# Head sums inverted once and spread by TensorE, with several pieces of work moved, in a transformer kernel on one core

**Trace summary.** One profiled execution on the slowest core, in us unless ns is written; L12 is line 12 of the kernel. 1 busy time (PEld: TensorE's weight loads), 2 busy tenths in 40 slices (PEclk: granted clock), 3 DMA queues, 4 the chain that ended last, 5 costly groups with the idle time before them and its releaser, 6 DMA issues.

```text
span 2457.2 us, 38274 instructions
## 1 busy us (share of the span) xinstructions
PE 2027.2 (82%) x13466; PEld 1601.4 (65%) x13466; DVE 1398.3 (57%) x3917; ACT 1204.0 (49%) x2574; POOL 647.6 (26%) x664
## 2 busy tenths in 40 slices
PE   3877872588788788998899899989998999789884
PEld 2666552476557556876787678667866876666763
DVE  4776626453556675566656665756584365355522
ACT  3665313444446456555645654665464546245421
POOL 3111003323130133234223332332243133022052
PEclk9899875799899999999999999999999999899987
DMA  7100000112211322322132213223222312312121
GB/s 237 50 1 1 2 0 0 32 43 63 59 46 43 74 53 62 86 56 57 57 92 63 67 50 80 70 57 72 65 63 65 90 52 65 84 41 56 37 64 47
DMA packets 228943, 141.24 MB, mean 57 GB/s; under 512 B 116489, under 2 KB 206732, under 8 KB 228754
## 3 DMA queue, kind: packets, MB, share of 16 engines
q1 hardware_dynamic: 174320, 85.60, 14.3%
q0 software_dynamic: 16960, 34.74, 4.9%
q10 hardware_dynamic: 37474, 18.46, 2.7%
HBM read 82.48 MB, written 57.16 MB: 57 GB/s over the span
## 4 chain that ended last, share of the span: by engine, by line
PE 53%; DVE 21%; ACT 13%; issue 6%; DMA 4%; POOL 2%; SPq 2%; ACTq 0%; POOLq 0%; DVEq 0%
PE PS L908 15%; PE PS L876 9%; PE PS L1207 4%; PE PS L1170 3%; PE PS L1188 3%; PE PS L1193 3%; DVE AR L1085 2%; ACT AR L362 2%; PE PS L1446 2%; ACT AR L1141 2%; DVE xnT L1269 2%; DVE small L332 2%; DVE AR L795 2%; PE PS L911 2%; ACT xn L362 1%
## 5 line engine op out<-in xcount | busy, mean ns | idle before, releaser
L908 PE MATMUL PS<-AR,W 128*128 128x256 f32 x2560 | 637.6, 396 | 31.4 <-DVE AR L795 16.2
L795 DVE TENSOR_TENSOR AR<-AR,PS 128x512 f32<-128x512 f32 (+1 forms) x384 | 228.6, 597 | 616.4 <-ACT AR L837 496.2
L908 PEld LDWEIGHTS PS<-AR,W 128*128 128x128 f32 x2560 | 486.5, 199 | 99.7 <-DVE AR L797 18.5
L837 ACT ACTIVATE AR<-PS 128x512 f32<-128x512 f32 (+1 forms) x384 | 200.9, 525 | 540.4 <-PE PS L908 415.2
L1141 ACT ACTIVATE AR<-PS 128x512 f32<-128x512 f32 x512 | 303.6, 600 | 227.8 <-PE PS L1193 222.4
L1085 DVE TENSOR_REDUCE AR<-PS 128x2 f32<-128x512 f32 x512 | 335.1, 688 | 134.1 <-PE PS L1170 130.1
L876 PE MATMUL PS<-AR,WO 128*128 128x256 f32 (+1 forms) x1536 | 356.9, 382 | 0.0
L876 PEld LDWEIGHTS PS<-AR,WO 128*128 128x128 f32 (+1 forms) x1536 | 295.0, 193 | 42.5
L1170 PE MATMUL PS<-AR 128*128 128x256 bf16 x1024 | 202.4, 284 | 42.1 <-DVE AR L1085 26.0
L743 POOL DMA_INDIRECT AR<-YE,gidx1c x128 | 129.0, 1008 | 381.8 <-issue 278.8
L743 POOL DMA_INDIRECT AR<-YE,gidx x128 | 128.6, 1005 | 346.8 <-ACT AR L1141 303.3
(11 more groups left out here) (357 smaller groups left out, 2717.7 us busy)
## 6 DMA issues: line engine op xcount, KB each, us to landing
AR<-XE SPq DMA_DIRECT2D x128, 128.0 KB, 2.2
YE<-AR ACTq DMA_DIRECT2D x128, 128.0 KB
AR<-QD SPq DMA_DIRECT2D x384, 32.0 KB
QD<-AR SPq DMA_DIRECT2D x8, 768.0 KB, 5.2
AR<-KD SPq DMA_DIRECT2D x64, 96.0 KB
W<-in_L_ffn_w_kernel_dram SPq DMA_DIRECT2D x2, 2560.0 KB, 13.4
OD<-AR SPq DMA_DIRECT2D x128, 36.0 KB
X<-in_L_attn_dense_dram SPq DMA_DIRECT2D x8, 512.0 KB, 4.2
```

What stands on the lines that cost most here:

```text
L795: ins = dve.tensor_tensor(hf[:, cols], gl[i % 2][:, cols], H[:, 2 * (i % 2) + 1, cols], ALU.mult)
L908: mm = pe.matmul(H[:, b0, b * CAP:(b + 1) * CAP], w0[:, e, hb * P:(hb + 1) * P], xeT[e % 2], start=True, stop=True)
```

**Old kernel.**

| | before |
|---|---|
| time, median of 3 | 2450.24 us (2449.69 to 2452.5) |
| the profiled execution | 2459.05 us, span 2457.2 us |
| mean granted TensorE clock | 0.932 |
| TensorE busy | 2027.2 us, 82% |
| TensorE busy from 950 to 1050 us | 94.42 us |
| VectorE busy | 1398.3 us, 57% |
| ScalarE busy | 1204.0 us, 49% |
| GpSimd busy | 647.6 us, 26% |

**Task.**

```python
x = x + 0.5 * _L0_ffn_ref(_layernorm(x), L0_ffn_rhs)
x = x + _L0_attn_ref(_layernorm(x), ...)        # Nystrom attention, edge gate
x = x + 0.5 * _L0_ffn_ref(_layernorm(x), L0_ffn_rhs)
x = x + 0.5 * _L1_ffn_ref(_layernorm(x), ...)   # 8 experts
x = x + _L1_attn_ref(_layernorm(x), ...)
x = x + 0.5 * _L1_ffn_ref(_layernorm(x), ...)   # the same 8 experts

def _L0_attn_ref(...):            # landmarks, pseudo-inverse, and the edges:
    contrib = adj_vals * data[adj_rows, adj_cols]
    A_raw = jax.ops.segment_sum(contrib, adj_rows, num_segments=n)
    alpha = jax.nn.softmax(A_raw)
    ...
def _L0_ffn_ref(lhs, rhs):
    q_lhs = jnp.clip(jnp.round(lhs / lhs_scale), -INT8_MAX, INT8_MAX).astype(jnp.int8)
    q_rhs = jnp.clip(jnp.round(rhs / rhs_scale), -INT8_MAX, INT8_MAX).astype(jnp.int8)
    ...
def _L1_attn_ref(x, wq, bq, wu, bu):      # HEADS = 16, 8 dims a head
    q = jnp.einsum('bse,oe->bso', x, wq) + bq
    qh = q.reshape(HEADS, b, s, hd)
    kh = qh
    vh = qh
    scores = jnp.einsum('hbqd,hbkd->hbqk', qh, kh) * scale
    attn = jax.nn.softmax(scores, axis=-1)
    out = jnp.einsum('hbqk,hbkd->hbqd', attn, vh)
    out = out.reshape(b, s, emb)
    return jnp.einsum('bse,oe->bso', out, wu) + bu
def _L1_ffn_ref(inputs, router_w, w0_kernel, w1_kernel, wo_kernel):
    # top-2 routing, capacity 256, then per expert (gelu(x w0) * (x w1)) wo, and the weighted sum
```

**Change tried.** The head sums come from OD as 128 rows of 128 numbers instead of eight copies of 16x1024, VectorE inverts them once, and TensorE multiplies a 0/1 matrix (`heads`, made by GpSimd) with them so that each inverse stands in its eight dims' rows in PSUM; VectorE multiplies the sums by that in two halves, each projected and added in turn, in slots 6 to 9 of the experts' stage. With it go these moves: the layer norm "e" of a round starts in the attention's last slots; rounds -1 and 0 give their experts to one call, without a break between them; the clearing of KA and QA moves behind the first scatter on GpSimd; in the edge stage ScalarE's squares are made one step ahead with three buffers, the quantised product uses two PSUM banks, fewer zero matmuls are issued and the order on three engines differs.

```diff
@@ -404,6 +405,9 @@
         FIRST_Q = (tmp, SIDE, qT, qI)
         ROUND_Q = (tmp2, SIDE2, qT2, qI2)
 
+        def product_bank(where, h):
+            return PS[:, 0, :] if where is FIRST_Q and h == 1 else where[1]
+
         def q_dve(dve, n, g, l, rows, where):
             tmp, side, qT, qI = where
             ch = Chain(dve, S["q_ch"], n * Q_CH)
...
@@ -428,9 +432,10 @@
                 dve.wait_ge(S["q_mm"], 2 * n + h + 1)
                 for t in range(HT):
                     u = h * HT + t
-                    ch.step(dve.scalar_tensor_tensor(tmp[:, u, :], side_tiles(side)[:, t, :], qscale[:, u:u + 1],
-                                                     RS[:, :], ALU.mult, ALU.mult))
-                ch.wait()
+                    ch.step(dve.scalar_tensor_tensor(tmp[:, u, :], side_tiles(product_bank(where, h))[:, t, :],
+                                                     qscale[:, u:u + 1], RS[:, :], ALU.mult, ALU.mult))
+                if h == 1 or where is ROUND_Q:
+                    ch.wait()
                 if h == 0:
                     dve.nop().then_inc(S["q_half"], 1)
                 else:
...
             def product(h):
                 if h == 0:
                     pe.wait_ge(S["q_qT"], n + 1)
-                else:
+                elif where is ROUND_Q:
                     pe.wait_ge(S["q_half"], n + 1)
                 for t in range(HT):
                     u = h * HT + t
-                    mm = pe.matmul(side[:, t * P:(t + 1) * P], qT[:, u * P:(u + 1) * P], qrhs[:, :],
+                    mm = pe.matmul(product_bank(where, h)[:, t * P:(t + 1) * P], qT[:, u * P:(u + 1) * P], qrhs[:, :],
                                    start=True, stop=True)
                 mm.then_inc(S["q_mm"], 1)
 
...
@@ -1143,6 +1148,7 @@
                     out(i // 16 if i % 16 > 4 else i // 16 - 1, (i // 4 - 1) % 4)
                 if li == 5 and c + 1 < NPC:
                     turned(c + 1)
+            beside(NS)
             if n is not None:
                 out(NC - 1, 3)
 
...
@@ -1253,22 +1259,26 @@
 
         nf = tmp[:, :, :].rearrange("p a b -> p (a b)")
 
+        sums, shares = xnT[:, 0:P], xnT[:, P:2 * P]
+        nf_half = [nf[:, h * HT * P:(h + 1) * HT * P] for h in range(2)]
+
         def atail_sp(sp, n):
             for k in range(2):
                 sp.wait_ge(S["a_od%d" % k], 32 * NC * (n + 1))
+            for u in range(TG):
+                sp.dma_start(sums[u * AH:(u + 1) * AH, :], OD[AD, :, u * P:(u + 1) * P]).then_inc(S["a_den"], 16)
             sp.dma_start(nf, OD[0:AD].rearrange("d g t -> (d g) t")).then_inc(S["a_num"], 16)
-            for d in range(AD):
-                sp.dma_start(xnT[d * AH:(d + 1) * AH, :], OD[AD]).then_inc(S["a_num"], 16)
 
         def atail_dve(dve, n, g, ch):
-            def divide(q):
-
-                sl = slice(q * 256, (q + 1) * 256)
-                if q == 0:
-                    dve.wait_ge(S["a_num"], 16 * 9 * (n + 1))
-                dve.reciprocal(xnT[:, sl], xnT[:, sl]).then_inc(S["a_rc"], 1)
-                dve.wait_ge(S["a_rc"], 4 * n + q + 1)
-                dve.tensor_tensor(nf[:, sl], nf[:, sl], xnT[:, sl], ALU.mult).then_inc(S["a_on"], 1)
+            def invert():
+                dve.wait_ge(S["a_den"], 16 * TG * (n + 1))
+                dve.reciprocal(shares, sums).then_inc(S["a_rc"], 1)
+
+            def share(h):
+                if h == 0:
+                    dve.wait_ge(S["a_num"], 16 * (n + 1))
+                dve.wait_ge(S["a_sp"], 4 * n + 2 * h + 2)
+                dve.tensor_tensor(nf_half[h], nf_half[h], SIDE, ALU.mult).then_inc(S["a_on"], 1)
 
             def bias():
                 xg = X[:, bass.ds(g * TG, TG), :]
@@ -1284,20 +1294,36 @@
                     dve.wait_ge(S["a_add"], 2 * n + 2)
                     dve.nop().then_inc(S["x_done"], 1)
 
-            return [lambda q=q: divide(q) for q in range(4)] + [lambda: add(0), lambda: add(1), bias]
+            return invert, lambda: share(0), lambda: add(0), lambda: share(1), lambda: add(1), bias
 
         def atail_pe(pe, n):
+            def spread(h):
+                if n == 0 and h == 0:
+                    pe.wait_ge(S["a_heads"], P // 32)
+                if h == 0:
+                    pe.wait_ge(S["a_rc"], n + 1)
+                else:
+                    pe.wait_ge(S["a_add"], 2 * n + 1)
+                for t in range(HT):
+                    u = h * HT + t
+                    j, odd = divmod(u, 2)
+                    rows = slice(32 * j, 32 * (j + 1))
+                    if t == 2:
+                        mm.then_inc(S["a_sp"], 1)
+                        pe.wait_ge(S["a_sp"], 4 * n + 2 * h + 1)
+                    mm = pe.matmul(SIDE[:, t * P:(t + 1) * P], heads[rows, odd * P:(odd + 1) * P], shares[rows, :],
+                                   start=True, stop=True, tile_position=(32 * j, 0))
+                mm.then_inc(S["a_sp"], 1)
+
             def half(h):
-                pe.wait_ge(S["a_on"], 4 * n + 2 * h + 2)
-                if h == 1:
-                    pe.wait_ge(S["a_add"], 2 * n + 1)
+                pe.wait_ge(S["a_on"], 2 * n + h + 1)
                 for t in range(HT):
                     u = h * HT + t
                     mm = pe.matmul(SIDE[:, t * P:(t + 1) * P], nf[:, u * P:(u + 1) * P], wuT[:, :],
                                    start=True, stop=True)
                 mm.then_inc(S["a_y"], 1)
 
-            return lambda: half(0), lambda: half(1)
+            return lambda: spread(0), lambda: half(0), lambda: spread(1), lambda: half(1)
 
         def hold(eng, sem, v):
...
@@ -1423,7 +1449,7 @@
             for u in range(2):
                 pe.matmul(H[:, u, 0:SEQ], zrow[:, 0:P], zrow, start=True, stop=False)
 
-        LULL = {1: 2, 2: 2, 8: 6, 10: 4}
+        LULL = {2: 2, 8: 4, 10: 2}
         TAKEN = (0, 2, 4, 6, 7, 8, 10, 12, 13, 14)
 
         def ones_made(g, j):
@@ -1721,17 +1747,24 @@
 
         def edges_act(act, g, lo, hi):
 
-            for j in range(lo, hi):
-                if j not in TAKEN:
-                    continue
-                q, n = j % DEEP, ones_made(g, j)
-                if n > 2:
-                    act.wait_ge(S["ed_a"], n - 2)
-                act.activation(apart[n % 2], iota, ACT.Square,
+            mine = [j for j in range(lo, hi) if j in TAKEN]
+
+            def square(j):
+                n = ones_made(g, j)
+                if n > 3:
+                    act.wait_ge(S["ed_a"], n - 3)
+                act.activation(apart[n % 3], iota, ACT.Square,
                                bias=nerf[:, bass.ds(EG * g + j, 1)]).then_inc(S["ed_sq"], 1)
+
+            for j in mine[:1]:
+                square(j)
+            for j, follows in zip(mine, mine[1:] + [None]):
+                n = ones_made(g, j)
+                if follows is not None:
+                    square(follows)
                 act.wait_ge(S["ed_mm"], EG * g + j + 1)
                 act.wait_ge(S["ed_sq"], n)
-                act.activation(ER[:, q, :], apart[n % 2], ACT.Relu, bias=one_c[:, 0:1],
+                act.activation(ER[:, j % DEEP, :], apart[n % 3], ACT.Relu, bias=one_c[:, 0:1],
                                scale=-1.0).then_inc(S["ed_a"], 1)
 
         def b_dve(dve):
...
@@ -1954,6 +1987,10 @@
         FILL = (-1, 0)
         SOON_SCORES = (20, 20, 21, 21, 22, 22, 22, 23, 23, 23)
 
+        def run_of(R):
+
+            return max(R.i, 0)
...
                 return b
 
             def one(R):
+                if R.i == 0:
+                    return
                 n = R.g(-1) if R.has(-1) else None
                 ch = None if n is None else Chain(dve, S["a_ch"], n * A_CH + 5)
                 b = Beside()
...
@@ -2059,25 +2098,30 @@
                           *zip((40, 42, 44, 46), combine_dve(dve, 1, R.g(-3), R.run(SUMS, "c1"))))
                 if r1_beside(R) == "attention":
                     b.put(*r1(R))
+                if R.i > 0 and R.has(2):
+                    le = ln_dve(dve, L_MAIN + R.norm("e", 2), R.g(2))
+                    b.put((58, le[0]), (61, le[1]))
                 attend_dve(dve, n, ch, b)
 
-                if R.i in FILL:
-                    experts_dve(dve, R.after().heavy("m0", 0), fill(R))
+                if R.i == -1:
+                    for N in (R, R.after()):
+                        experts_dve(dve, N.after().heavy("m0", 0), fill(N))
                     return
 
                 b = Beside()
                 if R.has(-1):
                     ta = atail_dve(dve, n, n, ch)
-                    b.put((2, ta[6]), *zip((13, 13, 14, 14, 16, 18) if turned_last(R) else (4, 4, 5, 5, 7, 9), ta))
+                    b.put((2, ta[5]), *zip((13, 14, 16, 17, 19) if turned_last(R) else (4, 6, 7, 8, 9), ta))
...
-                    le = [lambda: None] * 3 if ge == 0 else ln_dve(dve, L_MAIN + R.norm("e", 2), ge)
                     lq_ = ln_dve(dve, L_MAIN + R.norm("q", 2), ge)
```

(103 more changed lines are left out.)

**Outcome.** New time over old: 1.0203, so slower.

| | before | after |
|---|---|---|
| time, median of 6 | 2447.95 us | 2496.78 us (2492.37 to 2502.08) |
| ratio | | 1.0203, 95% interval 1.0188 to 1.0218 |
| span of the profiled execution | 2457.2 us | 2495.7 us |
| mean granted TensorE clock | 0.932 | 0.927 |
| TensorE, VectorE busy | 2027.2, 1398.3 us | 2046.2, 1355.1 us |

The account below looks back on a forecast made before the run. The prediction took TensorE to bound all three stages, busy 94% of the steady part, so only its idle stretches could be won. Terms of 18 + 4 + 8 + 9 = 39 us off 2450 gave 2411 us, range 2388 to 2438.

Parts of the forecast that it names:

- The largest item is the division: Division after each attention: VectorE's 8.8 us a group become 2.3; TensorE gains 18 us over 8 rounds, plus 4 in row waits.
- Part from the layer norm that now moves: TensorE's waits at L795 and L797, about 4 us a round, come partly from the layer norm moving into the attention's last slots.
- Joining the two filling stages removes a drain and a refill: Two filling expert stages: joining them removes the 6.6 us wait for XE and some waits beside it, counted as 8 us.
- Perhaps 9 us: Edge stage, TensorE waiting 51.9 us for ScalarE: squares one ahead, a second product bank and fewer zero matmuls give 9 us.
- The clearing memsets as hidden: Clearing memsets that move on GpSimd: taken as hidden, with no term in the sum.
- The strongest way to the other side: TensorE stalls at four new VectorE hand-overs, some 3 us more a round, and the edge stage loses rhythm: 2460 us; slower 0.05.

**Why the prediction was wrong: the price lay in two lines of the schedule, not in the division.**

The prediction said 2411 us (2388 to 2438), faster with a chance of 0.90. The kernel took 2496.8 us against 2448.0, ratio 1.0203 (1.0188 to 1.0218).

**The step that failed.** The sum's largest term, 22 us off for the division, was mis-sized: measured, the division brought 9.1. And the sum has no term at all for two changed slot numbers that the same diff holds, which cost 50.4 and 43.6 us; each of them alone outweighs the 39 us that the whole sum promised.

**The main cause.** Two moves that look like trifles made TensorE wait once or more a round. First, VectorE's steps of the quantised product went one slot later (18 to 19, and the others to 21, 22 and 23), and ScalarE's layer norm ahead of it too, while TensorE's steps stayed in slots 20, 21 and 22; and the attention's query images were in VectorE's slot 19 already. These lines of the diff stand among those left out above:

```diff
-(14, lq_[1]), (15, lq_[2]), (18, qq[0]), (20, qq[1]), (21, qq[2]), (22, qq[3]))    # VectorE
+(14, lq_[1]), (17, lq_[2]), (19, qq[0]), (21, qq[1]), (22, qq[2]), (23, qq[3]))
```

With these slots alone put back, the changed kernel took 2446.4 us, 50.4 less; made alone in the kernel before, the move cost 43 us (2492.4 against 2449.0). Second, SyncE's loads for the division went ahead of expert 2's rows. With them alone put back behind those rows the kernel took 2453.2 us, 43.6 less. With both put back it took 2407.1 us, ratio 0.9837 (0.9808 to 0.9866) to before.

**The first move, in detail.** Each engine takes its pieces in program order. In a full round of the changed kernel TensorE reached slot 20's turn of the quantised rows while VectorE was still quantising in slot 19 and stood there 3.4 us; behind it VectorE made the images before it came back to the experts' products, 7.1 us in a row; the next steps, in equal slots on both engines, cost another 2.5 us; and in slot 18 TensorE waited 2.0 us for ScalarE, whose layer norm had moved too. Slots 16 to 23 went from 23.0 to 33.1 us in the mean of the four full rounds, those that carry every piece. When TensorE's steps were moved one slot later as well, 25.5 of the 50.4 us came back (2471.3 us): that half is the lost distance between TensorE and VectorE. Of the other half that kernel's trace shows two parts. TensorE waited 3.0 us in each full round for an expert's product that VectorE made behind quantising and images, 12.1 us in all, and for ScalarE's copy it waited 21.2 us where it waits 10.2 with the slots put back. In the round whose images stand in another slot only 1.7 of the 10.9 us stayed. No run took the images or ScalarE's norm out alone, so the split of this half rests on the trace.

**The second move, in detail.** The loads wait until the attention's last stores have landed and then take 4.0 us to issue (3.57 for eight small ones, 0.42 for the large one). Expert 2's rows were queued behind them and left 6.0 us later than before, counted from the attention's last stores. TensorE waited for them in six rounds: 3.6 and 3.7 us in two of the full ones, where its own products ahead ran slower, and 6.5 to 7.3 us in the rest. The Trainium skill's "DMA: Bandwidth & Descriptors", section "Anatomy of one DMA — SWDGE (gpsimd) path", written for DMAs that GpSimd issues, says that DMA engines do not wait on semaphores and that such a wait happens on the issuing sequencer before dispatch. SyncE's queue in this trace agrees: nothing behind the wait leaves before it is over.

**The clock made both dearer.** Windows of one round of the changed kernel (from:to, length, busy us of TensorE, its weight loads, VectorE, ScalarE and GpSimd, then TensorE's granted clock, the DMA share and GB/s):

```profile
1158.00:1164.00 6.00, 2.42 (x13) 1.81 (x12) 4.89 (x17) 3.00 (x7) 2.98 (x3) 1.00 0.55 168
1164.00:1170.00 6.00, 5.84 (x22) 4.54 (x22) 2.19 (x3) 3.58 (x8) 0.98 (x1) 0.72 0.08 24
```

```profile
1224.00:1230.00 6.00, 2.57 (x16) 2.13 (x16) 5.79 (x15) 0.52 (x1) 0.00 (x0) 0.91 0.01 3
1230.00:1234.00 4.00, 4.00 (x18) 3.20 (x18) 2.64 (x5) 1.13 (x3) 3.04 (x4) 0.71 0.12 35
```

In the first of each pair TensorE stands idle for over 3 us; in the second it is busy throughout and part of it runs at the lower level, 1.2 GHz. Twelve products took 4.01 us there that take 2.75 at 2.4 GHz. The Trainium skill's "TensorE: Matmul & The Clock Gate", section "HAM oscillation — how this bites in real kernels", describes this: idle gaps between bursts of matmuls send the array back to half rate. The trace agrees. Not every low stretch belongs to the two moves: in slots 0 and 1 of that round twenty products took 7.03 us against 4.48 in the same round before, with no new wait ahead of them; one of the four full rounds of the kernel before has such a stretch too (5.76 us). How much of the two costs is clock was not measured apart.

**Step by step.**

- "The largest item is the division": it was expected to bring 22 us (4 us a round of waits back less 1.7, and 4 us of waits for the divided rows). This was mis-sized. With both moves put back, the new division and the old one took 2407.1 and 2416.2 us: 9.1 us, with intervals that just overlap (ratios 0.9808 to 0.9866 and 0.9856 to 0.9889), and in the profiled executions the same 1894 us from the first expert product to the last stage; 4.4 us of the 9.1 stand in the pseudo-inverse, where neither division runs, at a granted clock of 0.83 and 0.75. VectorE's share fell from 8.8 to 2.3 us a group as worked out, but the spreading costs TensorE 2.95 us a group and not 1.7, and TensorE is the busiest engine: in the full rounds slots 4 to 8 take 24.3 us with the new division and 23.0 with the old, while slots 0 to 3 take 7.3 and 8.1. The reciprocals on the kernel before's chain of waits did not show that removing them would shorten it.
- "Part from the layer norm that now moves": right in kind. With both moves put back, slots 0 to 3 take 7.3 us against 10.9, and 8.1 with the old division too, so most of this is the layer norm's.
- "Joining the two filling stages removes a drain and a refill", 8 us: wrong in sign, as far as the traces show. The gap between the two stages fell from 9.4 to 3.5 us, but what follows waits for gathers of the first stage's results, and in a joined stream the last expert's result is stored only while the second expert of the next stage is under way. The gathers began 102.2 us after the first expert product (515.27 - 413.1) and not 94.2 (551.70 - 457.5), and round 1 began 6.2 us later, counted from that product. No run took the joining out alone, so this rests on the two traces.
- "Perhaps 9 us" for the edge stage: far too low. It ends 34.0 us earlier; from one group's steps to the next it is 24.1 us instead of 27.5. TensorE's rows account for 33 of the 34: its steps' waits went from 51.9 us for ScalarE to 23.8 for ScalarE and 9.7 for VectorE (18.4 less), the waits of the quantised product, whose second bank is new, from 6.3 us to none, and the zero matmuls from 19.5 to 11.4 us of work. Which of the stage's edits ended the waits was not tried.
- The clearing memsets as hidden, at nothing: not so. Before, they ran from 383 to 399 us beside VectorE's quantising on the way to the first scatter, and its eight scalings took 3.96 us and its conversion 1.40; in the changed kernel, without them, 1.66 and 0.70. This is 3 us that the move gained. They now run from 408 to 424 us, behind the first scatter.
- The strongest way to the other side was put into the four new hand-overs of the division. That was the wrong place: the waits of TensorE in the changed kernel hold one for the reciprocal, 11.9 us, over at 2172 us, in round 7, and none for the shared rows. It passed over the shifted slot numbers of the quantised product, and the load slot that went from 3 to 2, though both stand in the diff. A changed slot on one engine with none on its partner was the sign.

So the sum was 39 us off. What happened, in the two traces, was about 44 off ahead of the first expert product, 6 on in the filling stages and 77 on in the rounds. With both moves put back the kernel took 2407.1 us, close to the 2411 predicted, but that is luck: the edge stage brought 25 us more than its term, and the division and the joining brought less than theirs.

**What to carry to other kernels.**

In a schedule where each engine's pieces have fixed slots, read every changed slot number against its partner's on the other engines: the distance between producer and consumer is the buffer, and the move that lost one slot of it cost more here (50.4 us) than the whole edge stage gained (34.0). A load that waits for a semaphore belongs behind those that don't on the same queue, counting its issue time too: here the wrong place cost 43.6 us. And work taken from VectorE can bring little where it puts new work on the busiest engine: here 6.5 us less a group on VectorE and 2.95 more on TensorE left the rounds as long as they were.

**What was not expected of the hardware.**

- A reciprocal costs four times a multiplication of the same shape on VectorE: 1746 ns against 447 ns for 128x256, and 947 ns for 128x128, so a good part of it is per column and little fixed.
- Small DMA issues on SyncE are not free: eight loads of 8 KB took 3.57 us to issue, 0.45 each, the same as eight of 64 KB (3.68).
- VectorE's steps in SBUF can take twice as long and more while GpSimd clears memory beside it: 3.96 us against 1.66 for eight scalings of 128x128, 1.40 against 0.70 for a conversion of 128x1024, but 1.22 and 1.22 for a sum over 128x1024.
- Four products of 32 rows by 128 columns with two semaphore waits take 1.47 us of TensorE, where the four full 128-row products of the projection take 1.05: the short contraction saved no time here.
